# Two-tower encoder kernel: big loads issued at another unit, and the first low part of x made at another place

### What does this kernel compute?

```python
def enc(W1, b1, g, be, W2, b2):
    h = gelu(_ln(x @ W1.T + b1, g, be), approximate=False)
    return (h @ W2.T + b2).reshape(Bsz, N, D)        # 1024 x 4 x 512
sr = enc(er_W1, er_b1, er_g1, er_be1, er_W2, er_b2)  # W1, W2: 2048 x 2048
si = enc(ei_W1, ei_b1, ei_g1, ei_be1, ei_W2, ei_b2)
...
qr = heads(sr @ Wq_r.T + bq_r)                       # the score stage reads sr, si back
...
h = jnp.concatenate([z, r_x], axis=1)                # x also goes into the top layer
h = jnp.maximum(h @ W_top1 + b_top1, 0.0)
```

### Which lines change?

The load of x of the second half is issued at unit 2 of chunk 1 of the last L2 phase, where it was at unit 6 of chunk 0. The two loads ahead of the next stage are issued at unit 2 of chunks 1 and 3, where they were at unit 6 of chunks 0 and 2. The splits of the first of those loads are made in chunk 2 instead of chunk 1. VectorE makes the first low part of x of the second half before it reads the accumulators of the last chunk of the first half, where it made it after them.

```diff
@@ SyncE @@
-                            if u == 6 and kind == L2 and enc == 1 and peeled:
+                            if u == 2 and kind == L2 and enc == 1 and c == 1:
                                 with sp.If(half < NHALF - 1):
                                     sp.wait_ge(s_out[0], half * S_OUT + S_OUT)
                                     load_x(sp, NHALF - 1)
-                            if u == 6 and kind == L2 and enc == 1 and c in (0, 2):
+                            if u == 2 and kind == L2 and enc == 1 and c in (1, 3):
                                 with sp.If(half > 0):
                                     ...
-                                    if c == 2:
+                                    if c == 3:
                                         sp.wait_ge(ahead_lo, AHEAD)
                                     sp.dma_start(qk_raw[:, :, :], ...)
@@ ScalarE @@
-                            if kind == L2 and enc == 1 and c == 1 and u % 2 == 1:
+                            if kind == L2 and enc == 1 and c == 2 and u % 2 == 1:
@@ VectorE @@
-                for u in range(XU):
+                def low_x(half, u):
                     dve.wait_ge(x_hi_done, half * XU + u + 1)
                     dve.tensor_tensor(a_lo[:, u * UNIT_K:(u + 1) * UNIT_K, :], x_unit(u),
                                       a_hi[...], ALU.subtract).then_inc(x_lo_done, 1)
+
+                with dve.If(half < NHALF - 1):
+                    low_x(half, 0)
+                for u in range(1, XU):
+                    low_x(half, u)
...
-                        if kind == L2 and enc == 1 and c == 1:
+                        if kind == L2 and enc == 1 and c == 3:
+                            with dve.If(half < NHALF - 1):
+                                low_x(half + 1, 0)
+                        if kind == L2 and enc == 1 and c == 2:
                             with dve.If(half > 0):
                                 for i in range(AHEAD):
                                     ...
```

### What did one profiled run look like?

One profiled execution on the slowest core, in us unless ns is written; L12 is line 12 of the kernel. 1 busy time (PEld: TensorE's weight loads), 2 busy tenths in 40 slices (PEclk: granted clock), 3 DMA queues, 4 the chain that ended last, 5 costly groups with the idle time before them and its releaser, 6 DMA issues. The chain is left out here.

```text
span 3052.4 us, 38824 instructions
## 1 busy us (share of the span) xinstructions
PE 2958.2 (97%) x15084; PEld 2434.2 (80%) x15084; DVE 1344.3 (44%) x1977; ACT 1078.2 (35%) x1579; POOL 1041.1 (34%) x505
## 2 busy tenths in 40 slices
PE   8999999999999999999999999989999989999997
PEld 7787788878787787887878888878787878887785
DVE  2103443400101333431125665674555446999963
ACT  2112222211211232232223333243334336888852
POOL 4444444444444444444433333342435310000100
PEclk9999999999999999999999999998999999999999
DMA  4322223343333222334431011003364353333610
GB/s 169 104 97 101 93 90 115 109 177 123 104 117 103 94 96 93 104 124 157 175 102 43 29 44 43 29 30 120 126 223 153 126 208 123 103 119 114 208 70 14
DMA packets 129802, 333.59 MB, mean 109 GB/s; under 512 B 16002, under 2 KB 64130, under 8 KB 118404
## 3 DMA queue, kind: packets, MB, share of 16 engines
q1 hardware_dynamic: 119652, 282.46, 26.8%
q0 software_dynamic: 10016, 49.35, 4.8%
HBM read 263.09 MB, written 68.69 MB: 109 GB/s over the span
## 5 line engine op out<-in xcount | busy, mean ns | idle before, releaser
L285 POOL TENSOR_TENSOR w_lo<-raw,w_hi 128x1024 fp32r<-128x1024 f32 x272 | 657.8, 2419 | 886.9 <-ACT w_hi L239 886.9
L239 ACT ACTIVATE w_hi<-raw 128x1024 fp32r<-128x1024 f32 x272 | 288.6, 1061 | 1150.4 <-PE acc L320 1123.2
L318 PE MATMUL acc<-w_hi,a_hi 128*128 128x512 f32 x1152 | 457.5, 397 | 26.4 <-DVE a_lo L347 15.9
L319 PE MATMUL acc<-w_lo,a_hi 128*128 128x512 f32 x1152 | 450.9, 391 | 0.0
L320 PE MATMUL acc<-w_hi,a_lo 128*128 128x512 f32 x1152 | 450.7, 391 | 0.0
L318 PEld LDWEIGHTS acc<-w_hi,a_hi 128*128 128x128 f32 x1152 | 217.4, 189 | 82.4 <-issue 16.3
L320 PEld LDWEIGHTS acc<-w_hi,a_lo 128*128 128x128 f32 x1152 | 217.4, 189 | 46.6
L319 PEld LDWEIGHTS acc<-w_lo,a_hi 128*128 128x128 f32 x1152 | 217.7, 189 | 43.2
L318 PE MATMUL acc<-a_hi,w_hi 128*128 128x512 f32 x512 | 201.1, 393 | 6.1 <-POOL w_lo L285 6.1
L318 PE MATMUL acc<-b_hi,w_hi 128*128 128x512 f32 x512 | 203.3, 397 | 1.8 <-DVE hid_i L400 1.8
L319 PE MATMUL acc<-a_lo,w_hi 128*128 128x512 f32 x512 | 200.6, 392 | 0.0
(11 more groups left out here) (380 smaller groups left out, 6707.3 us busy)
## 6 DMA issues: line engine op xcount, KB each, us to landing
raw<-enc_w SPq DMA_DIRECT2D x272, 512.0 KB, 3.4
s_raw<-s_t SPq DMA_DIRECT2D x32, 1024.0 KB, 7.1
a_t<-a_out SPq DMA_DIRECT2D x64, 512.0 KB, 4.6
qk_r_hi<-a_t POOLq DMA_DIRECT2D x32, 1024.0 KB, 5.1
late_w<-piece SPq DMA_DIRECT2D x18, 512.0 KB, 5.3
hid_r<-x_t SPq DMA_DIRECT2D x8, 1024.0 KB, 9.3
s_t<-hid_r SPq DMA_DIRECT2D x32, 256.0 KB, 3.7
s_t<-hid_i SPq DMA_DIRECT2D x32, 256.0 KB, 4.2
```

Of the source, the lines that this page charges most:

```text
L239: act.activation(w_hi[:, u % 2], raw[:, u % 2], ACT.Copy).then_inc(w_hi_done, 1)
L285: pool.tensor_tensor(w_lo[:, u % 2], raw[:, u % 2], w_hi[:, u % 2], ALU.subtract).then_inc(raw_free, 1)
L318: pe.matmul(acc[t][:, :], s_hi, m_hi, start=(k == 0), stop=False)
L319: pe.matmul(acc[t][:, :], s_hi, m_lo, start=False, stop=False)
```

### How fast was the old version?

| | |
|---|---|
| time, median of 3 | 3055.53 us (3055.49 to 3058.26) |
| the profiled execution | 3054.33 us, span 3052.4 us |
| mean granted TensorE clock | 0.989 |
| TensorE busy | 2958.2 us (97%) |
| VectorE / ScalarE / GpSimd busy | 44% / 35% / 34% |
| DMA | 333.59 MB, 109 GB/s over the span |

### Did it help?

Change in run time: -0.3%.

| | before | after |
|---|---|---|
| time, median | 3055.49 us (3054.08 to 3058.26, 7 runs) | 3046.99 us (3043.49 to 3051.74, 7 runs) |
| the profiled execution | 3054.33 us, span 3052.4 us | 3043.82 us, span 3041.4 us |
| TensorE busy | 2958.2 us | 2954.0 us |
| mean granted clock | 0.989 | 0.990 |

The ratio is 0.997, with a 95% interval of 0.9959 to 0.9981: the medians differ by 8.5 us, a small gain that is clear of the spread.

The account below looks back on a forecast made before the run. The prediction took TensorE to set the encoder's time, at one matmul per 0.227 us, so only gaps could be won back. Its sum was 3055.5 - 7 + 0.7 - 6 = about 3043; it predicted 3043.5 us, range 3039.5 to 3049.5.

Parts of the forecast that it names:

- The low part would fit ahead of the reads: At the turn: the 1.2 us low part of x fits before VectorE's accumulator reads, its input being ready at about 780.8.
- The gap and the clock loss at the turn go, less 0.7 us for a late third piece: At the turn between halves: about 7 us of gap and clock loss goes, with 0.7 us taken off for the third piece.
- The risk: At the turn: the third weight piece sits behind the 1 MB store and may be late, put at 0.7 us.
- the 7 us for gap and clock: At the turn: TensorE's 4.75 us gap plus some 2.4 us of lowered clock, about 7 us in all.
- The loads would cost 2.7 us instead of 9.3, a gain of 6: At the three big loads: without the wait for the store and its traffic, each costs 0.8 to 1 us.
- The third load's wait: At the third big load, with no just-issued store to wait for: TensorE's wait cost only 0.7 us at full clock.
- Nothing behind needs the moved loads: Behind the encoder: the last moved load lands some 30 us before the encoder ends; later stages shift as a whole.

### Why the prediction came out as it did

The prediction was 3043.5 us, range 3039.5 to 3049.5, faster with a chance of 0.88; measured were 3046.99 us at first and 3046.01 us in a second set of ten. Direction and range hold; the middle was 2.5 to 3.5 us too low. The kernel before took 3055.49 us beside the first set and 3057.07 beside the second, so the gain was 8.5 and 11.1 us where 12 was forecast.

**The main cause.** TensorE sets the encoder's time, and the change shortens its gaps at three places: two where a weight piece came late behind a 4 MB load that had itself waited for a store, and the turn from the first half of the batch to the second, where TensorE waited for the first low part of x. TensorE's waits there fell from 2.08 and 3.15 us to 0.55 and 0.84, and from 4.75 us to 0.27 (with a new one of 2.38 us behind it). In the traces before and after, the stretch of three chunks with the load of x went from 134.39 to 131.27 us, the turn between the halves from 94.40 to 90.25, and the stretch of the two other big loads, those for the next stage, from 180.09 to 176.27: 11.1 us, as much as the two spans differ (3052.4 and 3041.4 us). Both parts of the change count. With the low part of x moved alone the ratio to the kernel before was 0.9986 (0.9976 to 0.9995), with the loads moved alone 0.9981 (0.9971 to 0.999), with both 0.9967 (0.9958 to 0.9977) on the same chip.

**The low part would fit ahead of the reads: nearly.** The prediction gave it 1.2 us and saw it done before the first accumulator. It took 2.59 us. GpSimd ran a subtraction from 776.51 to 778.92 us, the low part began at 777.42 and ended at 780.01, which is 1.09 us after GpSimd's end: it waited. Before, the first read began 2.0 us ahead of TensorE's last end in the chunk (782.17 and 784.17 us); the same distance from its end at 780.78 us puts the first accumulator at about 778.8. The four reads now began at 779.93 us, some 1.1 us later, and TensorE had a gap of 0.27 us instead of none; the weight load ahead of it had waited for that read. The Trainium skill, in "SBUF — State Buffer", section "SBUF: two separate sides", says that VectorE and GpSimd hold a shared port pair exclusively for a whole instruction, also when VectorE has two SBUF inputs and the GpSimd instruction reads SBUF. With that rule the trace agrees: 2.59 us where the same operation takes 1.21 at its shortest, and the next low part, begun at 784.07 us, took 1.37 and ended 1.08 us after a GpSimd subtraction (781.95 to 784.36 us).

**The gap and the clock loss at the turn go, less 0.7 us for a late third piece: the 0.7 us is the term that missed in size.** The gap of 4.75 us fell to 0.27 and the clock stayed at its upper level, 98 matmuls in 25 us instead of 80. But the third weight piece was split only at 789.87 us, after ScalarE had been idle 4.20 us for DMA, and TensorE stood 2.38 us. Its buffer was free at 778.92 us, when GpSimd's subtraction ended, and it was issued at 784.62: 3.7 of these 5.7 us the queue waited for VectorE's last read of the accumulators (to 782.64), and 2.0 it took to issue the 1 MB store. Predicted for the turn was 6.3 us net, measured 4.15, and 5.3 in a second trace. The risk was named and mis-sized by a factor of three. With that store issued two units later the wait was gone and the turn took 87.36 us instead of 90.25, so the store, with its own wait, was the cause. That is 7.04 us below the 94.40 of before: the 7 us for gap and clock were right, though the clock's part of them is 25 - 80 x 0.227 - 4.75 = 2.1 us rather than 2.4. That kernel's median (3046.33 us) was no lower, though, so a gain of the whole time from it isn't shown.

**The loads would cost 2.7 us instead of 9.3, a gain of 6: about right in size (6.9 us in the first trace, 5.6 in the second), and half wrong in reason.** The prediction put the gain on the wait for the store and on its traffic. By these runs only the wait counts. (The third load's wait was read as 0.7 us from a window that ends before the wait does; it was 0.84 us.) The next weight piece is ready for ScalarE 14.3 to 16.2 us after the 4 MB load goes out, wherever the load stands and whatever went before. The three values of a cell are the load of x, the first and the second other load:

| kernel | load issued behind its piece by, us | from the load's issue to the split of the next piece, us | TensorE's wait, us |
|---|---|---|---|
| before | 1.60; 1.62; 0.54 | 15.0; 16.1; 14.8 | 2.08; 3.15; 0.84 |
| low part moved alone | 1.54; 1.67; 0.55 | 15.1; 16.0; 15.2 | 2.07; 3.12; 1.25 |
| after | 0.58; 0.69; 0.55 | 14.5; 14.7; 14.9 | 0.55; 0.84; 0.91 |
| after, a second trace | 0.57; 0.69; 0.55 | 14.5; 14.8; 16.2 | 0.52; 1.01; 2.20 |
| loads moved alone | 0.56; 0.69; 0.55 | 14.3; 15.8; 16.2 | 0.30; 1.97; 2.20 |
| after, with the store at the turn later | 0.56; 0.70; 0.55 | 14.7; 14.7; 15.5 | 0.71; 0.88; 1.47 |
| each load held back until the chunk before was done | 1.97; 1.93; 1.93 | 14.8; 15.4; 14.6 | 2.21; 2.81; 1.98 |
| x and the first behind a store, no wait | 0.58; 0.71; 0.55 | 14.7; 15.0; 14.7 | 0.73; 1.20; 0.77 |

In all 24 cases TensorE's wait is, within 0.1 us, the sum of the two columns before it less 14.5 us. The unit's own pace is fixed, so what the load loses ahead of its issue TensorE loses behind it. The other term, from the issue of the load to the split, varied by 1.3 us at one place between two traces of one kernel (14.9 and 16.2); at the load of x it was also a little longer wherever the load was late (14.8 to 15.1 against 14.3 to 14.7). Why it varies isn't shown. Of the 3.8 us by which the three waits are shorter in after than before, 1.9 come from the earlier issue and 1.9 from this other term. Two lines of the kernel before, the first other load and the split that it delayed:

```profile
1405.73 0.40 SPq L200 DMA_DIRECT2D qk_raw<-qk_w  x1
```

```profile
1421.81 1.06 ACT L239 ACTIVATE w_hi<-raw 128x1024 fp32r<-128x1024 f32 x1 [9.32 <-DMA raw<-enc_w]
```

In the kernel before, the x load and the first other load waited about 1.1 us for a store to land. With the loads at the new place but held back by 1.4 us, the kernel took 3054.6 us, ratio 0.9993 (0.9983 to 1.0003), where the kernel after has 0.9967: nearly all of the gain is gone. In its trace the stretches with the loads were 7.9 us longer than after, for a delay of 4.0 us in sum: the three waits grew by 4.7 us, and after two of them the clock fell. Another 1.6 us were lost at the turn, where a wait of 2.63 us for the third piece was followed by a fall of the clock. With two loads put right behind a store that they don't wait for it took 3046.1 us, like the kernel after. What remains is the load's own burst: three waits of 2.3 us in sum in the trace of after, near the 2.7 predicted. But they vary: the stretch of the two other loads took 176.27, 177.70 and 178.67 us in three traces with the same order of loads.

**What was missing from the forecast.** In the profiled executions, 11.0 us against the 12 forecast: the turn brought 2.1 us less than its 6.3, the loads 0.9 more than their 6. The rest of the miss in the first set of runs is that the profiled execution was 3.2 us faster than their median; no trace was taken of a slower one, so where that time lies is open.

**Nothing behind needs the moved loads: right.** From the last chunk's read to the end it took 1489.97 us before, 1490.51 and 1490.54 after.

### What carries over to other kernels?

Where a small prefetch runs behind a big load on one queue, as here, ask first when the load goes out, and only then how much traffic stands near it: each us that its issue was held back, by a wait for a store for instance, came back as a wait of the bottleneck engine, and with the clock nearly twice (7.9 us for 4.0, in one trace). Move such a load to a point where its wait is long satisfied. And when you close a gap, read what the freed engine asks for next: here the third piece behind a store, which the old gap had hidden, took back 2.4 us of 4.5. A wait on a queue delays everything behind it, small pieces too.

### What did the runs show of the hardware?

**The length of a gap alone doesn't decide whether the clock falls.** In the kernel before, TensorE stood 2.08 us at the x load, in the kernel whose loads were held back 2.21 us at the same load. Matmul after the gap, and the window around it, before:

```profile
646.28 0.49 PE L318 MATMUL acc<-a_hi,w_hi 128*128 128x512 f32 x1 [2.08 <-POOL w_lo L285]
```

```profile
643.00:653.00 10.00, 7.92 (x29) 6.04 (x28) 1.39 (x3) 1.78 (x2) 4.69 (x2) 0.83 0.33 106
```

And with the loads held back:

```profile
668.34 0.49 PE L319 MATMUL acc<-a_hi,w_hi 128*128 128x512 f32 x1 [2.21 <-POOL w_lo L286]
```

```profile
665.00:675.00 10.00, 7.79 (x34) 6.12 (x34) 0.00 (x0) 2.72 (x3) 4.70 (x2) 1.00 0.57 185
```

The shorter gap cost five more matmuls, 1.1 us. The contrast is larger between the kernel with the low part moved alone, whose wait of 2.56 us at the turn left the clock up, and the wait of 1.98 us for the piece behind the last held-back load, after which it fell:

```profile
797.70 0.49 PE L318 MATMUL acc<-w_hi,a_hi 128*128 128x512 f32 x1 [2.56 <-POOL w_lo L285]
```

```profile
797.00:802.00 5.00, 4.30 (x19) 3.58 (x20) 0.00 (x0) 0.00 (x0) 2.92 (x2) 1.00 0.66 203
```

```profile
1533.77 0.49 PE L319 MATMUL acc<-a_hi,w_hi 128*128 128x512 f32 x1 [1.98 <-POOL w_lo L286]
```

```profile
1532.00:1537.00 5.00, 3.23 (x10) 2.58 (x11) 0.00 (x0) 0.89 (x1) 3.98 (x2) 0.79 0.36 125
```

What decides it isn't shown. The Trainium skill, in "TensorE: Matmul & The Clock Gate", section "What's actually happening", says that the clock follows TensorE's recent activity and that the point of change differs from run to run. The traces agree in so far as gaps of nearly equal length had different outcomes.

**Some of the spread of the times lies in how long the clock stays down behind a stage change.** In its profiled execution the kernel with the store at the turn issued later took 5 us longer behind the encoder than the kernel after (1495.58 and 1490.51 us; before, 1489.97). Windows of 10 us each from 510 us after the last chunk's read, before and then with the later store; the program is the same there.

```profile
2072.43:2082.43 10.00, 10.00 (x64) 8.81 (x62) 7.69 (x20) 2.63 (x6) 7.78 (x4) 0.93 0.00 0
2082.43:2092.43 10.00, 10.00 (x56) 9.33 (x57) 0.17 (x1) 0.00 (x0) 0.00 (x0) 0.58 0.00 0
2092.43:2102.43 10.00, 10.00 (x80) 7.99 (x80) 1.41 (x2) 1.26 (x2) 0.00 (x0) 0.90 0.01 2
```

```profile
2058.82:2068.82 10.00, 10.00 (x54) 8.60 (x53) 8.89 (x20) 3.60 (x10) 7.61 (x4) 0.83 0.01 2
2068.82:2078.82 10.00, 10.00 (x51) 10.00 (x50) 0.00 (x0) 0.00 (x0) 0.16 (x1) 0.53 0.00 0
2078.82:2088.82 10.00, 10.00 (x71) 8.23 (x73) 1.51 (x3) 1.27 (x2) 0.00 (x0) 0.79 0.01 2
```

In the second kernel the lower clock (1.2 GHz) lasts longer: 176 matmuls in the three windows instead of 200, which at 0.227 us each is about 5 us. In the kernel after, the three had 215, the last one 90 of them at full clock; yet its stages behind the encoder took no less in sum than before, so it lost as much elsewhere. Such losses are one part of the range of about 10 us that ten runs of one kernel cover, and a difference of 2 us in the encoder is not seen through it. Why it differs was not tried.
